# Three buffers for the query rows of an attention stage, released when a tile is scored

## The chip, the cores and the metric

The kernel runs on one core of a Trainium2 chip. The metric is the device time of one execution in microseconds. Before: a median of 2066.1 us over three runs (2063.37 to 2066.82).

## The reference

One transformer block over 4096 tokens of width 256, in float32:

```python
mod = (_silu(c) @ wmod).reshape(1, 6, 1, -1)      # sa, ca, ga, sb, cb, gb
h = _layernorm(x) * (1 + ca) + sa
x = x + ga * attention(h)                         # 16 heads of 16
h = _layernorm(x) * (1 + cb) + sb
x = x + gb * experts(h)                           # 8 experts, the top 2
...
mask = cols <= rows + 128
scores = einsum('bhqd,bhkd->bhqk', q, k) / sqrt(16)
attn = softmax(where(mask, scores, -inf))
out = einsum('bhqk,bhkd->bhqd', attn, v) @ Wo + bo
```

A query may see every key up to 128 positions behind its own, so late queries have many more keys than early ones.

## The kernel before

The stages run one after the other: layer norm, modulation and q, k, v (`attention_inputs`), a bound on each row's scores (`score_shifts`, `row_maxima`), attention (`attention`), the output projection and routing (`route`), and the experts (`experts`). The change touches `attention` alone, which lies from about 193 to 1285 us of the span.

Queries and keys were split into bfloat16 parts in an earlier stage and stand in device memory as `q_parts` and `k_parts`. `attention` loads them stacked, 99 rows deep, so that one bfloat16 product adds up the parts that a float32 score needs. One such load of queries or keys is `load_stack`: four DMAs, issued by SyncE (line 67 is the `dma_start` in it).

The work is cut in 4 groups of 4 heads, and each group in 8 tiles of 512 queries: 32 tiles, numbered r = 0 to 31, of which tile r belongs to group r // 8. All keys of a group (4096 x 4 heads, 3.2 MB) are held at once in one half of `k_rows`. The keys of the next group go to the other half.

A tile works through its keys in blocks of 128, for 4 heads each. The scores of these blocks are laid end to end and cut in chunks of up to 1536 columns. A tile with number t in its group has 3 blocks at the edge of the mask, of which only part counts (3072 columns in all, 2 chunks; the last tile of a group has 2560), and 4t + 2 full blocks of 4 x 512 columns. That makes 5 chunks (4.67 full ones) for tile 0 of a group, then 10, 16 (15.33), 21 (20.67), 26, 32, 37 and 42.

For each chunk:
- TensorE (`scores`, line 1009) writes the scores to one of two score buffers in PSUM, 12 matmuls for a chunk of full blocks and up to 56 for two edge chunks;
- ScalarE (line 1107) takes their exponentials into `probs`, a ring of six;
- GpSimd (line 1092) zeroes what lies beyond the mask, in edge chunks only;
- TensorE (`product`, line 1026) multiplies with v and adds to `ps_o`, two chunks behind (`LAG`).

At the end of a tile VectorE copies the sum out (line 1120) and TensorE transposes it (`transposes`, line 1038). The transposes of a tile stand in the program behind the scores of chunk 4 (`n == LAG + 1`) of the tile after it; only tile 0's stand in chunk 4 of tile 1, since there is nothing to transpose before. Then VectorE divides by the row sums (lines 1123, 1126). All of TensorE's instructions are written out, without a loop.

SyncE's program (`sync`) goes through the tiles in order. `q_rows` has two halves. For tile r it waits until tile r-2 has been transposed (line 983), issues the four loads, and waits until they have landed (`q_in`). Behind the queries of tile 3 of a group it issues the keys of the next group. TensorE waits for `q_in` ahead of the first scores of each tile.

Of the kernel before, what the change touches and what calls it, by code (L numbers as in the profile page):

```python
# [10 lines left out]
BF16 = mybir.dt.bfloat16  # L11
# [4 lines left out]
S = 4096  # L16
# [4 lines left out]
GH = 4  # L21
G = H // GH
NT = S // P
C = 512
NC = S // C
# [3 lines left out]
STACK = ROWS + 3  # L29
# [18 lines left out]
Q_TERM = [0, 1, 2, 0, 1, 0]  # L48

def stack_runs(order, rows=STACK):

    runs = []
    for term, part in enumerate(order + ([3] if rows == STACK else [])):
        n = HD if part < 3 else STACK - ROWS
        if runs and runs[-1][1] + runs[-1][2] == part * HD:
            runs[-1][2] += n
        else:
            runs.append([term * HD, part * HD, n])  # L60
    return runs

def load_stack(eng, to, parts, order, heads, tokens, done, rows=STACK):

    for row, of, n in stack_runs(order, rows):
        eng.dma_start(to[row:row + n], parts[of:of + n, heads, tokens]).then_inc(done, 16)
# [790 lines left out]
def attention(nc, dram, keep):  # L858

    with ExitStack() as ctx:  # L860
        def sb(name, shape, dt):
            return ctx.enter_context(nc.sbuf_tensor(name, shape, dt))
# [4 lines left out]
        def sem(name):  # L867
            return ctx.enter_context(nc.semaphore(name))
# [7 lines left out]
        TILE_COUNT = G * NC  # L876

        K_IN = 16 * len(stack_runs(K_TERM))
        Q_IN = 16 * len(stack_runs(Q_TERM))

        k_rows = keep["k_rows"]
        q_rows = sb("at_q_rows", [STACK, 2 * GH * C], BF16)
        probs = sb("at_probs", [P, RING, WIDE], F32)
        out_T = sb("at_out_T", [P, C], F32)
        inv = sb("at_inv", [P, CB, GH], F32)
# [5 lines left out]
        ps_t = psum("at_turn", [P, CB, P], F32)  # L891

        k_in = keep["k_in"]
        q_in = sem("at_q_in")
        ready = sem("at_ready")
        scored = sem("at_scored")
        exped = sem("at_exped")
# [4 lines left out]
        turned = sem("at_turned")  # L902
# [17 lines left out]
        def place(step, h):  # L920

            at = step[3] + h * step[4]
            return (step[2] + at // WIDE, at % WIDE) if step[2] == 2 else (step[2], at)
# [5 lines left out]
        def chunk_base(g, tile):  # L929
            return g * group_chunks + sum(chunks_of[:tile])  # L930
# [4 lines left out]
        def pieces(tile, n):  # L935

            return [(i, h, place(step, h)[1]) for i, step in enumerate(tiles[tile]) for h in range(GH)
                    if place(step, h)[0] == n]

        def chunk_width(tile, n):  # L940
            return sum(tiles[tile][i][4] for i, _, _ in pieces(tile, n))
# [22 lines left out]
        def masks_upto(g, tile, n):  # L964

            return (g * sum(sum(m) for m in masks_of) + sum(sum(m) for m in masks_of[:tile])
                    + sum(masks_of[tile][:n + 1]))
# [3 lines left out]
        @block.sync  # L971
        def _(sp):
            def load_keys(g):
                half = g % 2
                load_stack(sp, k_rows[:, half * GH * S:(half + 1) * GH * S].rearrange("r (h s) -> r h s", h=GH),
                           dram["k_parts"], K_TERM, slice(g * GH, (g + 1) * GH), slice(0, S), k_in)

            for r in range(TILE_COUNT):
                g, tile = r // NC, r % NC
                half = r % 2  # L980

                if r >= 2:
                    sp.wait_ge(turned, r - 1)
                load_stack(sp, q_rows[:, half * GH * C:(half + 1) * GH * C].rearrange("r (h s) -> r h s", h=GH),
                           dram["q_parts"], Q_TERM, slice(g * GH, (g + 1) * GH), slice(tile * C, (tile + 1) * C), q_in)
                sp.wait_ge(q_in, (r + 1) * Q_IN)
                if tile == 3 and g + 1 < G:

                    sp.wait_ge(k_in, (g + 1) * K_IN)
                    load_keys(g + 1)  # L990
            sp.wait_ge(k_in, G * K_IN)

        @block.tensor
        def _(pe):
            def scores(g, tile, n, c):

                if c >= 2:
                    pe.wait_ge(exped, c - 1 + 1)
                k_at, q_at = (g % 2) * GH * S, ((g * NC + tile) % 2) * GH * C
                for i, h, column in pieces(tile, n):  # L1000
                    kb, first, _, _, width = tiles[tile][i]
                    done = 0
                    while done < width:
                        at = column + done
                        part = min(width - done, C - at % C)
                        q = q_at + h * C + first + done
                        k = k_at + h * S + kb * P
                        for b in range(0, P, CT):
                            ins = nc.tensor.matmul(ps_s[b:b + CT, c % 2, at:at + part], k_rows[:, k + b:k + b + CT],  # L1009
                                                   q_rows[:, q:q + part], start=True, stop=True)  # L1010
                        done += part
                ins.then_inc(scored, 1)

            def product(g, tile, i):

                r = g * NC + tile
                if i == 0 and r > 0:
                    pe.wait_ge(out_read, r + 1)
                step = tiles[tile][i]
                kb, first, width = step[0], step[1], step[4]  # L1020
                if kb > tile * CB:
                    pe.wait_ge(masked, masks_upto(g, tile, place(step, GH - 1)[0]))
                for h in range(GH):
                    n, column = place(step, h)
                    slot = (chunk_base(g, tile) + n) % RING
                    ins = nc.tensor.matmul(ps_o[h * CT:h * CT + HD + 1, first:C], v[:, kb, g * GH + h, :],  # L1026
                                           probs[:, slot, column:column + width], start=i == 0, stop=False,
                                           skip_group_check=True)
                ins.then_inc(pv_done, 1)

            def transposes(r):

                pe.wait_ge(out_read, r + 2)

                if r > 0:
                    pe.wait_ge(normed, r)
                for j in range(CB):
                    ins = nc.tensor.transpose(ps_t[:, j, :], out_T[:, j * P:(j + 1) * P], ident[:])
                ins.then_inc(turned, 1)

            pe.wait_ge(ready, 2)

            for h in range(GH):
                nc.tensor.matmul(ps_o[h * CT:(h + 1) * CT, :], zeros[:], probs[:, 0, 0:C], start=True, stop=False,
                                 skip_group_check=True)

            pv = [0, 0, 0]

            def products(upto):

                while pv[0] < G:
                    g, tile, i = pv
                    if chunk_base(g, tile) + place(tiles[tile][i], GH - 1)[0] >= upto:
                        return
                    product(g, tile, i)
                    pv[2] += 1
                    if pv[2] == len(tiles[tile]):
                        pv[1:] = [tile + 1, 0]
                        if tile + 1 == NC:
                            pv[0:2] = [g + 1, 0]  # L1060

            turn = 0
            for c, (g, tile, n) in enumerate(order):
                if n == 0:
                    if tile == 0:
                        pe.wait_ge(k_in, (g + 1) * K_IN)
                    pe.wait_ge(q_in, (g * NC + tile + 1) * Q_IN)
                scores(g, tile, n, c)

                if n == LAG + 1 and c > LAG + 1:  # L1070
                    transposes(turn)
                    turn += 1
                products(c - LAG + 1)
            for upto in range(len(order) - LAG + 1, len(order) + 1):
                pe.wait_ge(exped, upto + 1)
                products(upto)
            transposes(turn)
# [820 lines left out]
def adaln_attention_experts(nc, dram):  # L1898
# [5 lines left out]
    with ExitStack() as outer:  # L1904
# [8 lines left out]
        with ExitStack() as inner:  # L1913
            kept(inner, "ident_bf", [P, P], BF16)
            kept(inner, "mask_qk", [P, P], BF16)
            keep["k_in"] = inner.enter_context(nc.semaphore("k_in"))
            kept(inner, "too_wide", [1, 1], I32)
            kept(inner, "v", [P, NT, H, HD + 1], F32)
            attention_inputs(nc, dram, keep)

            kept(inner, "k_rows", [STACK, 2 * GH * S], BF16)
            score_shifts(nc, dram, keep)
            row_maxima(nc, dram, keep)
            attention(nc, dram, keep)
# [36 lines left out]
```

## Time and profile before

| | |
|---|---|
| median of 3 runs | 2066.1 us (2063.37 to 2066.82) |
| profiled execution, its own time | 2067.55 us |
| its span in the profile | 2065.8 us |
| TensorE matmul, busy | 1828.7 us (89%) |
| ScalarE, busy | 1337.1 us (65%) |
| VectorE, busy | 466.4 us (23%) |
| GpSimd, busy | 290.1 us (14%) |
| TensorE's granted clock, mean | 0.93 of full speed |

The span is the time between the first and the last instruction that the profile has. PE is TensorE's matmuls and PEld its weight loads, which overlap them; ACT is ScalarE, DVE VectorE, POOL GpSimd, SP SyncE (SPq is what it issues). Idle time is put down to whatever released the engine. "issue" is idle time for which the profile shows no releaser.

### The profile page before, as it was taken

What the parts mean: (1) busy time and instruction counts of PE and PEld (TensorE: products, weight loads), DVE (VectorE), ACT (ScalarE), POOL (GpSimd) and SP (SyncE); (2) the same over time, 40 slices, a digit from 0 to 9 for tenths busy, and PEclk for the clock granted to TensorE, in tenths of its full rate; (3) what the DMA queues carried; (4) which work ended last, traced back from release to release, by engine and by line L of the source; (5) the groups of instructions that cost most, each with busy time, mean ns of one, the idle gap of its engine ahead of it and who ended that gap; (6) DMA issues with size and microseconds to landing.
All of it is one profiled execution on the core that took longest, in us unless ns stands there. A gap on an engine that the chain in (4) does not pass through costs nothing. (4 is left out here: it accounts for less than half of the span.)

```text
span 2065.8 us, 47120 instructions
## 1 busy us (share of the span) xinstructions
PE 1828.7 (89%) x18425; PEld 949.3 (46%) x18426; DVE 466.4 (23%) x1368; ACT 1337.1 (65%) x1649; POOL 290.1 (14%) x333
## 2 busy tenths in 40 slices
PE   4944999999999999999999998664599999999995
PEld 3832333333333333333333332554376767666673
DVE  4954000000000000000000000445133333333331
ACT  3723999998899989999899998222233333333331
POOL 1000101001000010000111000356112121212111
PEclk8975999999999999999999999765799999999998
DMA  4464400003100003000000000962412122122223
GB/s 138 155 158 101 88 10 10 10 10 66 40 10 10 10 17 81 18 9 10 15 20 18 10 2 10 347 247 83 122 31 34 33 33 33 33 33 33 33 33 97
DMA packets 84274, 116.10 MB, mean 56 GB/s; under 512 B 9484, under 2 KB 76108, under 8 KB 83532
## 3 DMA queue, kind: packets, MB, share of 16 engines
q1 hardware_dynamic: 67064, 90.97, 15.5%
q0 software_dynamic: 13296, 17.80, 5.0%
q10 hardware_dynamic: 3760, 5.03, 0.9%
q8 instruction: 126, 2.06, 0.4%
q14 instruction: 28, 0.23, 0.0%
HBM read 73.03 MB, written 40.74 MB: 55 GB/s over the span
## 5 line engine op out<-in xcount | busy, mean ns | idle before, releaser
L1107 ACT ACTIVATE at_probs<-at_scores 128x1536 f32<-128x1536 f32 (+2 forms) x756 | 1023.4, 1436 | 62.7 <-PE at_scores L1009 57.4
L1009 PE MATMUL at_scores<-at_q_rows,kept_k_rows 99*32 99x512 bf16 (+3 forms) x9920 | 621.1, 363 | 38.3 <-ACT at_probs L1107 16.9
L1026 PE MATMUL at_out<-at_probs,kept_v 128*17 128x512 f32 (+3 forms) x4832 | 587.9, 565 | 5.0 <-DVE at_out_T L1120 4.9
L1009 PEld LDWEIGHTS at_scores<-at_q_rows,kept_k_rows 99*32 99x32 bf16 x9920 | 239.6, 97 | 564.3 <-ACT at_probs L1107 342.3
L1814 ACT ACTIVATE ex_hT<-ex_ps_hT,kept_b 128x128 f32<-128x128 f32 x568 | 154.2, 383 | 376.0 <-PE ex_ps_hT L1771 376.0
L1779 PE MATMUL ex_ps_y<-kept_w,ex_hT 128*128 x1136 | 258.7, 381 | 2.4 <-ACT ex_hT L1814 2.4
L1760 PE MATMUL ex_ps_h<-kept_w,ex_xT 128*128 x568 | 259.9, 601 | 0.9 <-DVE ex_xT L1829 0.9
L1120 DVE COPY at_out_T<-at_out 128x512 f32<-128x512 f32 x32 | 22.1, 692 | 972.1 <-PE at_out L1026 972.1
L1092 POOL TENSOR_SCALAR_AFFINE_SELECT at_probs<-at_probs 128x512 f32<-128x512 f32 (+2 forms) x156 | 83.0, 541 | 1014.7 <-ACT at_probs L1107 1013.3
L1779 PEld LDWEIGHTS ex_ps_y<-kept_w,ex_hT 128*128 128x128 f32 x1136 | 211.7, 191 | 28.6 <-issue 2.7
L1026 PEld LDWEIGHTS at_out<-at_probs,kept_v 128*17 128x17 f32 x4832 | 127.9, 98 | 130.3 <-DVE at_out_T L1120 19.9
L1739 POOL DMA_INDIRECT sums<-ex_y,ex_answer_to x71 | 110.7, 1560 | 486.9 <-DVE ex_y L1871 486.9
L1760 PEld LDWEIGHTS ex_ps_h<-kept_w,ex_xT 128*128 128x128 f32 x568 | 104.2, 194 | 105.8 <-issue 105.8
L1853 DVE COPY ex_h<-ex_ps_h 128x512 f32<-128x512 f32 x71 | 49.2, 692 | 229.5 <-PE ex_ps_h L1760 229.5
L1771 PE MATMUL ex_ps_hT<-kept_ident,ex_h 128*128 128x128 f32 x568 | 74.5, 275 | 0.0
L1353 POOL DMA_INDIRECT queue<-rt_xs,rt_row_int x64 | 65.6, 1026 | 56.5 <-DVE rt_row_int L1585 39.5
L1771 PEld LDWEIGHTS ex_ps_hT<-kept_ident,ex_h 128*128 128x128 f32 x568 | 67.3, 142 | 7.0
L1829 DVE TENSOR_SCALAR ex_xT<-ex_ps_x,kept_mod_cols 128x128 f32<-128x128 f32 x144 | 51.9, 403 | 21.3 <-PE ex_ps_x L1750 21.3
L1392 PE MATMUL rt_ps_o<-rt_wo,rt_aT 128*128 128x256 f32 x128 | 45.5, 533 | 9.1 <-ACT rt_aT L1463 9.1
L1750 PE MATMUL ex_ps_x<-kept_ident,ex_x_tile 128*128 128x128 f32 x144 | 28.1, 277 | 28.5 <-DMA ex_x_tile<-queue 24.7
L1750 PEld LDWEIGHTS ex_ps_x<-kept_ident,ex_x_tile 128*128 128x128 f32 x144 | 20.5, 144 | 66.2 <-issue 61.6
L1811 ACT COPY ex_h<-ex_ps_h 128x512 f32<-128x512 f32 x71 | 45.0, 634 | 4.2 <-PE ex_ps_h L1760 4.2
(220 smaller groups left out, 963.0 us busy)
## 6 DMA issues: line engine op xcount, KB each, us to landing
kept_w<-in_W SPq DMA_DIRECT2D x16, 1024.0 KB, 11.3
ex_x_tile<-queue SPq DMA_DIRECT2D x72, 129.5 KB, 2.1
k_parts<-kparts SPq DMA_DIRECT2D x8, 768.0 KB, 3.7
q_parts<-qparts SPq DMA_DIRECT2D x8, 768.0 KB, 3.7
at_q_rows<-q_parts SPq DMA_DIRECT2D x32, 192.0 KB
kept_k_rows<-k_parts SPq DMA_DIRECT2D x4, 1120.0 KB
x_rows<-in_x SPq DMA_DIRECT2D x4, 1024.0 KB, 13.9
kept_k_rows<-k_parts SPq DMA_DIRECT2D x8, 512.0 KB
```

What stands on the lines that cost most here:

```text
L1009: ins = nc.tensor.matmul(ps_s[b:b + CT, c % 2, at:at + part], k_rows[:, k + b:k + b + CT], q_rows[:, q:q + part], start=True, stop=True)
L1026: ins = nc.tensor.matmul(ps_o[h * CT:h * CT + HD + 1, first:C], v[:, kb, g * GH + h, :], probs[:, slot, column:column + width], start=i == ...
L1092: nc.gpsimd.affine_select(out=part, in_=part, compare_op=ALU.is_ge, fill=0.0, base=0, pattern=pattern, channel_multiplier=-1).then_inc(mas ...
L1107: nc.scalar.activation(probs[:, c % RING, 0:width], ps_s[:, c % 2, 0:width], ACT.Exp).then_inc(exped, 1)
L1353: pool.indirect_dma_start(dram["queue"], bass.IndirectOffsetOnAxis(ap=row_int[:, u, j, i:i + 1], axis=0), xs[:, u, j, :], None).then_inc(s ...
L1739: pool.indirect_dma_start(dram["sums"], bass.IndirectOffsetOnAxis(ap=answer_to[:, tile:tile + 1], axis=0), y[:, tile % 2, :], None, comput ...
L1760: ins = nc.tensor.matmul(ps_h[i][:], xT[:, k, :], w1[:, bass.ds(e, 1), k, i * C:(i + 1) * C].rearrange("p a f -> p (a f)"), start=k == 0, ...
L1771: ins = nc.tensor.transpose(ps_hT[:, f, :], h[:, f * P:(f + 1) * P], ident[:])
L1779: ins = nc.tensor.matmul(ps_y[u][:, 0:D], hT[:, f, :], w2[:, bass.ds(e, 1), f, :].rearrange("p a d -> p (a d)"), start=f == 0, stop=f == F ...
L1814: nc.scalar.activation(hT[:, f, :], ps_hT[:, f, :], ACT.Relu, bias=b1[:, bass.ds(e * FF + f, 1)]).then_inc(rectified, 1)
L1829: ins = nc.vector.tensor_scalar(xT[:, k, :], ps_x[:, k * P:(k + 1) * P], mod_cols[:, 6 + k:7 + k], mod_cols[:, 4 + k:5 + k], ALU.mult, ALU ...
L1853: nc.vector.tensor_copy(h[:, C:2 * C], ps_h[1][:]).then_inc(h_copied[1], 1)
```

## The change

`q_rows` gets three parts in place of two, each with a semaphore of its own. SyncE refills a part as soon as the tile that used it has all its scores (`scored` has reached the number of chunks up to and with tile r-3), no longer when it is transposed, and does not wait for a load to land before it goes on. At the end it waits for all loads once.

```diff
-        q_rows = sb("at_q_rows", [STACK, 2 * GH * C], BF16)
+        Q_BUFFERS = 3
+        q_rows = sb("at_q_rows", [STACK, Q_BUFFERS * GH * C], BF16)
...
-        q_in = sem("at_q_in")
+        q_in = [sem(f"at_q_in_{u}") for u in range(Q_BUFFERS)]
...
                 g, tile = r // NC, r % NC
-                half = r % 2
-
-                if r >= 2:
-                    sp.wait_ge(turned, r - 1)
-                load_stack(sp, q_rows[:, half * GH * C:(half + 1) * GH * C].rearrange("r (h s) -> r h s", h=GH),
-                           dram["q_parts"], Q_TERM, slice(g * GH, (g + 1) * GH), slice(tile * C, (tile + 1) * C), q_in)
-                sp.wait_ge(q_in, (r + 1) * Q_IN)
+                u = r % Q_BUFFERS
+
+                if r >= Q_BUFFERS:
+                    done = r - Q_BUFFERS + 1
+                    sp.wait_ge(scored, chunk_base(done // NC, done % NC))
+                load_stack(sp, q_rows[:, u * GH * C:(u + 1) * GH * C].rearrange("r (h s) -> r h s", h=GH),
+                           dram["q_parts"], Q_TERM, slice(g * GH, (g + 1) * GH), slice(tile * C, (tile + 1) * C),
+                           q_in[u])
                 if tile == 3 and g + 1 < G:
 
                     sp.wait_ge(k_in, (g + 1) * K_IN)
                     load_keys(g + 1)
             sp.wait_ge(k_in, G * K_IN)
+            for u in range(Q_BUFFERS):
+                sp.wait_ge(q_in[u], Q_IN * len(range(u, TILE_COUNT, Q_BUFFERS)))
...
-                k_at, q_at = (g % 2) * GH * S, ((g * NC + tile) % 2) * GH * C
+                k_at, q_at = (g % 2) * GH * S, ((g * NC + tile) % Q_BUFFERS) * GH * C
...
-                    pe.wait_ge(q_in, (g * NC + tile + 1) * Q_IN)
+                    r = g * NC + tile
+                    pe.wait_ge(q_in[r % Q_BUFFERS], (r // Q_BUFFERS + 1) * Q_IN)
```

## Rows read from the trace of the kernel before

**Rows 1.** The page, costliest groups: busy us, mean ns | idle before.
```profile
L1107 ACT ACTIVATE at_probs<-at_scores 128x1536 f32<-128x1536 f32 (+2 forms) x756 | 1023.4, 1436 | 62.7 <-PE at_scores L1009 57.4
```

**Rows 2.** Waits, attention stage, TensorE's and SyncE's: us, times, longest.
```profile
PE at_scores L1009 <- DMA at_q_rows<-q_parts: 12.1, 4, 3.9
...
SPq L983 <- PE at_turn L1038: 853.4, 27, 56.4
```

**Rows 3.** Timeline of TensorE: start us, us [idle before], tile 0 and tile 9.
```profile
203.94 1.07 PE L1009 MATMUL at_scores<-at_q_rows,kept_k_rows 99*32 99x512 bf16 x8
...
474.74 2.75 PE L1009 MATMUL at_scores<-at_q_rows,kept_k_rows 99*32 99x384 bf16 x56 [3.88 <-DMA at_q_rows<-q_parts]
```

**Rows 4.** Timeline, the transposes in tiles 8 to 10 and 12, and likewise.
```profile
469.43 0.66 PE L1038 MATMUL at_turn<-kept_ident,at_out_T 128*128 128x128 f32 x4
483.12 0.65 PE L1038 MATMUL at_turn<-kept_ident,at_out_T 128*128 128x128 f32 x4
497.83 0.66 PE L1038 MATMUL at_turn<-kept_ident,at_out_T 128*128 128x128 f32 x4
555.14 0.66 PE L1038 MATMUL at_turn<-kept_ident,at_out_T 128*128 128x128 f32 x4
...
745.09 0.66 PE L1038 MATMUL at_turn<-kept_ident,at_out_T 128*128 128x128 f32 x4
759.14 0.66 PE L1038 MATMUL at_turn<-kept_ident,at_out_T 128*128 128x128 f32 x4
773.84 0.66 PE L1038 MATMUL at_turn<-kept_ident,at_out_T 128*128 128x128 f32 x4
827.75 0.66 PE L1038 MATMUL at_turn<-kept_ident,at_out_T 128*128 128x128 f32 x4
...
1017.72 0.66 PE L1038 MATMUL at_turn<-kept_ident,at_out_T 128*128 128x128 f32 x4
1029.96 0.66 PE L1038 MATMUL at_turn<-kept_ident,at_out_T 128*128 128x128 f32 x4
1044.67 0.66 PE L1038 MATMUL at_turn<-kept_ident,at_out_T 128*128 128x128 f32 x4
1096.23 0.66 PE L1038 MATMUL at_turn<-kept_ident,at_out_T 128*128 128x128 f32 x4
```

**Rows 5.** Timeline of TensorE at its three idle times called issue.
```profile
249.68 0.61 PE L1009 MATMUL at_scores<-at_q_rows,kept_k_rows 99*32 99x512 bf16 x7 [0.29 <-issue]
...
521.27 1.04 PE L1009 MATMUL at_scores<-at_q_rows,kept_k_rows 99*32 99x512 bf16 x7 [2.93 <-issue]
...
794.82 0.40 PE L1009 MATMUL at_scores<-at_q_rows,kept_k_rows 99*32 99x512 bf16 x4 [1.98 <-issue]
```

**Rows 6.** Timeline of SyncE: the key loads for groups 1, 2 and 3.
```profile
231.76 2.50 SPq L67 DMA_DIRECT2D kept_k_rows<-k_parts  x4
...
503.41 1.61 SPq L67 DMA_DIRECT2D kept_k_rows<-k_parts  x4
...
779.21 1.61 SPq L67 DMA_DIRECT2D kept_k_rows<-k_parts  x4
```

**Rows 7.** The page, DMA queues: packets, MB, share of 16 engines.
```profile
q8 instruction: 126, 2.06, 0.4%
```

**Rows 8.** Windows: us, PE, PEld, DVE, ACT, POOL busy, clock, DMA share, GB/s.
```profile
222.50:223.00 0.50, 0.50 (x15) 0.17 (x8) 0.00 (x0) 0.50 (x2) 0.09 (x1) 1.00 0.15 33
...
492.00:492.50 0.50, 0.50 (x17) 0.22 (x13) 0.00 (x0) 0.50 (x2) 0.00 (x0) 1.00 0.11 33
...
518.50:519.00 0.50, 0.00 (x0) 0.00 (x0) 0.17 (x1) 0.50 (x1) 0.47 (x1) 1.00 0.18 33
...
768.00:768.50 0.50, 0.50 (x16) 0.20 (x12) 0.00 (x0) 0.50 (x2) 0.00 (x0) 1.00 0.12 33
```

**Rows 9.** Windows, the stretch behind the idle time that ends at 521.27.
```profile
520.00:530.00 10.00, 8.69 (x91) 3.86 (x94) 0.68 (x2) 4.88 (x4) 0.29 (x1) 0.66 0.38 118
```

**Rows 10.** Windows, from tile 9's wait to the next idle time called issue.
```profile
470.86:519.50 48.64, 42.49 (x641) 16.89 (x642) 3.44 (x7) 39.45 (x29) 7.60 (x14) 0.93 0.40 75
```

## The prediction

> **What bounds the kernel now.** I first read the waits of the attention stage (195 to 1285 us of the span), because the change touches nothing else. ScalarE's exponentials are the largest group of the page, 1023.4 us [rows 1], and TensorE keeps pace with them. Two waits bear on the change [rows 2]: SyncE stands 853.4 us for transposes, which costs nothing while the next tile's queries are already in, and TensorE's score matmuls stand four times, 12.1 us in all, for query rows. The timeline at one of these places [rows 3] shows why. The loads of tile 9 (the second tile of head group 1) can go out only behind the transposes of tile 7, which run from 469.43 to 470.09 [rows 4]. Those transposes stand in chunk 4 of tile 8, which is its last, so the load begins when it is needed. TensorE resumes at 474.74, 4.65 us later, with 3.88 us of nothing before. The other two large waits are the same place in groups 2 and 3; the fourth is the start at 193 us.
>
> What such a stall costs is read from the starts of the transposes, which stand at a fixed place, chunk 4 of each tile (in tiles with number 0 in their group too, except the very first). From tile 8 to tile 9 it takes 483.12 - 469.43 = 13.69 us, in group 2 14.05, in group 3 12.24 [rows 4]. Undisturbed, I get it from other intervals: tile 1 is 10 chunks long and the interval that crosses it takes 14.71 us, so the 4.67 chunks of tile 0 take 6.9; an interval without a stall over tiles 2 and 3 of group 3, 1096.23 - 1044.67 = 51.56 us for 15.33 + 20.67 = 36 chunks, gives 6.7. ScalarE's mean instruction of 1.436 us [rows 1] gives 6.7 too. I take 7.0, with 6.5 and 7.6 as ends. So the three stalls cost 13.69 + 14.05 + 12.24 - 21.0 = 19.0 us (17.2 to 20.5), more than the 10.8 us of waiting, since ScalarE also refills and TensorE's granted clock is down afterwards.
>
> A second kind of stall matters more for judging the change. TensorE stands 2.93 us at 521.27 and 1.98 us at 794.82, with no semaphore as cause, and 0.29 us at 249.68 [rows 5]. Each lies 15.6 to 17.9 us behind the issue of a key load for the next group, at 503.41, 779.21 and 231.76 [rows 6]: 521.27 - 503.41 = 17.86, 794.82 - 779.21 = 15.61, 249.68 - 231.76 = 17.92. The queue named instruction moved 2.06 MB in 126 packets, 16.3 KB each [rows 7]; in stretches of 0.5 us these are the lone 33 GB/s (16.5 KB), one per 8.5 to 9.5 us throughout attention, and one lands at 518.5 to 519 while TensorE is idle [rows 8]. 
>
> **The change part by part.** *Three buffers and the earlier release.* The load of tile r no longer waits for transposes of tile r-2 but for the last scores of tile r-3. Tile 9 is loaded during tile 7, 50 us early; tiles 17 and 25 likewise. All three query stalls go: -19.0 us. No other tile comes near: the shortest other tile is 10 chunks, 14.7 us, against 4.65 us from release to use.
>
> *SyncE's wait for landing goes.* At the start twelve loads go out back to back instead of four. Tile 0's four are still first in the queue and the other eight behind them, so the price lies between 0 and what sharing with two more such loads could add, some 3 us (tile 9's load took 4.65 us alone); I take 0.3, since the order of issue speaks for the low end.
>
> *The key loads move, because they stand behind tile 3's query load on SyncE.* This is a moved step of 4 DMAs and 3.2 MB. Before, it followed the transposes of tile 1 of its group; now it follows the last scores of tile 0. For group 1 these end at 203.94 + 1.07 = 205.0 [rows 3]; four issues take 1.61 us [rows 6], so the queries of tile 3 are out at 206.7 and the keys start at 206.8 in place of 231.76. For group 2, tile 8's last scores stand just ahead of the transposes at 469.43: keys at 471.2 in place of 503.41. For group 3 (745.09) keys at 746.9 in place of 779.21. The keys are needed two hundred us later, so landing is no matter. Query loads queued behind them (tile 4 is needed three tiles on, some 66 us) are none either. The old late instruction blocks at 521.27 and 794.82 vanish: -8.1 us, and 0.7 for the one at 249.68 (a 0.29-us wait; bounds 0.3 to 0.7, by the row of 2.35 for 1.98), together -8.8.
>
> But the new places can have their own. The first block lands 15.6 to 17.9 us behind the issue of keys whenever it was asked for inside the transfer. I take 1.3 us as the delay from crossing into a block to the landing of the next packet, an estimate (TensorE stops at 518.34 and the lone packets stand 9.2 us apart on the mean, 492.2 plus three times that less 518.34 being 1.5; I shade it down). Then TensorE crosses into new blocks at packet minus 1.3:
> - Group 1's keys: usable 222.4 to 224.7; the crossing is 222.7 - 1.3 = 221.4 [rows 8]. Late by 1.0 to 3.3 us.
> - Group 2's keys: usable 486.8 to 489.1; the crossing that was at 492.2 - 1.3 = 490.9 comes 6.7 us earlier (tile 9's stall is gone), at 484.2. Late by 2.6 to 4.9.
> - Group 3's keys: usable 762.5 to 764.8; 768.2 - 1.3 = 766.9, less 7.0, is 759.9. Late by 2.6 to 4.9.
>
> Priced by the nearest rows, 2.35 for the first and 5.75 for each of the others, this gives back 13.9 us. A lower value comes from the other clock, that of the block's own request one crossing (9.2 us) ahead of the stall: the three blocks were usable 9.5, 12.1 and 11.2 us behind it, which makes the new ones late by 0.3 to 2.9 us each, at worst as dear as the 5.75 row and at best as the 0.7 above. Bounds: nothing for all three if the delay falls under 9.2 us; above, 3.3 + 4.9 + 4.9 plus 2.8 us of low clock each (5.75 - 2.93), 21.5.
>
> The row shows a late instruction block with TensorE idle 2.93 us [rows 5]. The Trainium skill (Runtime: NRT & Kernel Launch, Instruction fetch mechanics) says that the sequencer fetches the next 16 KiB through a queue of its own while it executes the current one, and that the cost is mostly hidden; by it the 13.9 would be 0 and the stalls at 521 and 794 would not be there, so this trace differs. The Trainium skill (DMA: Bandwidth & Descriptors, Queues, rings and completion order) has each DMA engine alternate between queues a packet at a time; by that a fetch is served by its own request time, which is the lower value.
>
> **The sum** against the profiled execution, 2067.55 us: -19.0 - 8.8 + 13.9 + 0.3 = -13.6, so 2053.9. The median of the runs shown is 2066.1, 1.45 lower, and the same difference gives 2052.5. All stages after attention only shift.
>
> **The rivals.** *A: instruction blocks are in time in the new places.* Then -27.5 + 0 = 2038.6. For it: one of the three old cases cost only 0.29 us of waiting, so a shift of a microsecond decides. Against it: 9.5 to 12.1 us from request to use are all over the 9.2 that there are, and the new requests stand as early in the transfer (3.8 to 5.4 us behind the keys' issue) as the two worse old ones (5.7 and 4.4). Partial relief is likelier than full. Chance 0.15.
>
> *B: one block earlier is caught as well, and the kernel is slower.* Between TensorE's wait at 470.86 and the stall at 518.35 it ran 641 + 642 = 1283 instructions [rows 10], and in that stretch packets landed for five blocks (before 475, near 483, 492, 501, and the late one), some 256 each, so a block begins right at tile 9's first instructions, at 470.9; its successor is asked for there, and in group 3's case some 40 instructions ahead of the wait, near 745.7. Keys now go out at 471.2 and 746.9. If this request waits for the keys too, it is usable at 487 to 489, while the crossing after it is 9.2 before 484.2, at 475.0: a stall of 12 to 14 us twice, instead of the 2.6 to 4.9 that I counted. Then 2 x 9.2 = 18 us on my sum, 2070.9. It decides when the request is made later than the first key DMA reaches the queue, a margin of 0.3 to 1.2 us. Against it: in the trace the block at this place landed inside tile 9's query load (no lone packet stands apart from it, and the interval over tile 9 is 1.4 us longer than that over tile 25, where no block is due), so a fetch that is asked for at the same time as a load gets through. Chance 0.08.
>
> *C: the query stalls return.* Were the loads late for another reason (the queue held by 3.2 MB of keys), a tile after the keys would wait. Tile 4 follows them by 50 us against 20 us of transfer. Or the time saved at the stall is not on the end's path; the intervals of [rows 4] contradict it. If so, no change, 2066. Chance 0.02.
>
> **How the numbers follow.** My forecast, with three late blocks more or less, has 0.75; its own range is 2045 to 2061 (17.2 + 8.4 - 21.5 - 1 = 3 us gained at the worst, 21 with half of the new stalls absent). For 8 in 10 I add rival A's end: 2038 to 2060. What a measurement here can tell from no change is 0.2%, 4.1 us: 2062 to 2070.2. Faster: 0.15 + 0.73 = 0.88. Within: 0.02 of the forecast, 0.02 of C and 0.03 of B, 0.07. Slower: 0.05, from B.
>
> **What the profile will show.** Right: transposes of tiles 8 to 9, 16 to 17, 24 to 25 about 7.0 us apart; no wait for query rows but the start's; keys issued near 207, 471 less what shifts, and 32 us ahead of before; idle of TensorE with no releaser some 15.6 to 17.9 us behind each key issue, and none at the old places. Intervals over tiles 10 and 11 (16 and 21 chunks) then 51.6 in every group. Wrong: such idle is missing (A), or it is over 10 us (B), or the interval stays at 13 (C). The granted clock would hold at full through a 2-us stall and fall after a 3-us one; if it doesn't fall, the late blocks cost some 5 us less.

## The result, and the profile after

The change takes 2060.05 us in the median of 8 runs (2055.77 to 2061.9); the kernel before, beside it, 2065.69 us (2063.37 to 2068.19). The ratio is 0.9968, with a 95% interval of 0.9958 to 0.9979: faster by 0.32%, or 6.6 us (the two medians differ by 5.6). The profiled execution took 2059.94 us, its span is 2058.1 us, against 2067.55 and 2065.8.

The waits of the attention stage after (us in total, times, longest). Compare [rows 2]: SyncE now stands for scores, not for transposes (first line). The second line is ScalarE's wait for scores. The third is TensorE's: leaving out its many short waits for ScalarE, the largest idle time ahead of its score matmuls has no releaser.
```profile
SPq L67 <- PE at_scores L1013: 867.1, 29, 56.4
...
ACT at_probs L1112 <- PE at_scores L1013: 50.2, 71, 4.2
...
PE at_scores L1013 <- issue: 10.2, 3, 4.2
```

The timeline of TensorE after (start us, us, idle time ahead): its first scores, and all idle times called issue of over 0.3 us, to be held against [rows 3] and [rows 5].
```profile
197.19 1.47 PE L1013 MATMUL at_scores<-at_q_rows,kept_k_rows 99*32 99x384 bf16 x24 [1.50 <-DMA at_q_rows<-q_parts]
...
225.08 0.39 PE L1013 MATMUL at_scores<-at_q_rows,kept_k_rows 99*32 99x256 bf16 x5 [2.73 <-issue]
...
493.39 1.36 PE L1013 MATMUL at_scores<-at_q_rows,kept_k_rows 99*32 99x128 bf16 x25 [3.27 <-issue]
...
763.33 0.61 PE L1013 MATMUL at_scores<-at_q_rows,kept_k_rows 99*32 99x128 bf16 x5 [4.15 <-issue]
```

The timeline of SyncE after: the key loads, to be held against [rows 6].
```profile
206.88 2.16 SPq L67 DMA_DIRECT2D kept_k_rows<-k_parts  x4
...
474.77 1.61 SPq L67 DMA_DIRECT2D kept_k_rows<-k_parts  x4
...
745.41 1.61 SPq L67 DMA_DIRECT2D kept_k_rows<-k_parts  x4
```

The query waits at tiles 9, 17 and 25 are gone; only the start's is left. The idle times called issue moved with the keys: 225.08 - 206.88 = 18.2, 493.39 - 474.77 = 18.6 and 763.33 - 745.41 = 17.9 us behind their issue. There are still three, and they are longer than the three of before.

The prediction read such idle times as late blocks: a block is some 256 of TensorE's instructions, and it is late when it is not there at the moment TensorE needs it. The trace bears this out. The lines of the DMA queue named q8 instruction in the change (packets, MB, share), first from 744.5 to 764 us, then from 760.3 to 760.5:
```profile
q8 instruction: 1, 0.02, 0.4%
...
q8 instruction: 1, 0.02, 43.4%
```
In these 19.5 us the queue moved one packet (two in the same stretch of before). It started at 760.39, and TensorE resumed at 763.33. In all 21 idle times of this kind in this document a packet of 16 KB of that queue starts 2.7 to 3.0 us before TensorE resumes.

The transposes after, the places of [rows 4] (start us, us):
```profile
212.36 0.65 PE L1042 MATMUL at_turn<-kept_ident,at_out_T 128*128 128x128 f32 x4
...
231.44 0.66 PE L1042 MATMUL at_turn<-kept_ident,at_out_T 128*128 128x128 f32 x4
...
473.00 0.65 PE L1042 MATMUL at_turn<-kept_ident,at_out_T 128*128 128x128 f32 x4
...
480.56 0.66 PE L1042 MATMUL at_turn<-kept_ident,at_out_T 128*128 128x128 f32 x4
...
501.64 0.66 PE L1042 MATMUL at_turn<-kept_ident,at_out_T 128*128 128x128 f32 x4
...
553.21 0.66 PE L1042 MATMUL at_turn<-kept_ident,at_out_T 128*128 128x128 f32 x4
...
743.19 0.66 PE L1042 MATMUL at_turn<-kept_ident,at_out_T 128*128 128x128 f32 x4
...
750.76 0.66 PE L1042 MATMUL at_turn<-kept_ident,at_out_T 128*128 128x128 f32 x4
...
772.60 0.66 PE L1042 MATMUL at_turn<-kept_ident,at_out_T 128*128 128x128 f32 x4
...
1014.14 0.66 PE L1042 MATMUL at_turn<-kept_ident,at_out_T 128*128 128x128 f32 x4
...
1021.71 0.66 PE L1042 MATMUL at_turn<-kept_ident,at_out_T 128*128 128x128 f32 x4
...
1036.42 0.66 PE L1042 MATMUL at_turn<-kept_ident,at_out_T 128*128 128x128 f32 x4
```

From these, and from the like lines that are not shown, interval by interval (tile 0's means the transposes that stand in the chunks of tile 0, and so on):

| interval (group 0, 1, 2, 3) | before | after |
|---|---|---|
| tile 0's to tile 1's | -, 13.69, 14.05, 12.24 | -, 7.56, 7.57, 7.57 |
| tile 1's to tile 2's | 14.70, 14.71, 14.70, 14.71 | 19.08, 21.08, 21.84, 14.71 |
| tile 2's to tile 4's | 52.23, 57.31, 53.91, 51.56 | 51.57, 51.57, 51.56, 51.56 |
| first to last of the stage | 1070.06 | 1062.01 |

Nothing else moved: wherever no stall lies, an interval repeats to 0.01 us. The first line gained 39.98 - 22.70 = 17.3 us, the third 0.66 + 5.74 + 2.35 = 8.8, and the second lost 4.4 + 6.4 + 7.1 = 17.9 us.

The price of the late blocks is more than the waiting. Windows after (us, busy time of PE, PEld, DVE, ACT, POOL, clock, DMA share, GB/s) around the three:
```profile
220.00:230.00 10.00, 7.17 (x104) 3.84 (x104) 0.69 (x1) 5.58 (x4) 2.38 (x4) 0.83 0.56 151
...
490.00:500.00 10.00, 6.73 (x74) 3.25 (x65) 0.52 (x1) 3.78 (x3) 2.38 (x4) 0.66 0.49 133
...
760.00:770.00 10.00, 6.67 (x73) 3.46 (x77) 0.00 (x0) 3.33 (x3) 1.86 (x3) 0.66 0.50 140
```
The granted clock averages 0.83, 0.66 and 0.66, so after all three idle times TensorE ran for a while at 1.2 GHz in place of 2.4, and ScalarE was busy for only a third to somewhat over a half of the 10 us.

### The profile page after: what moved, and what is told of

It reads as the page before. It is cut to its first block and busy times, and to the rows that moved or that the text cites. A ratio compares the mean times of both kernels' runs of the same rounds, so it can differ in the third digit from the quotient of the medians.

```text
span 2058.1 us, 47091 instructions
## 1 busy us (share of the span) xinstructions
PE 1825.8 (89%) x18425; PEld 948.7 (46%) x18426; DVE 465.4 (23%) x1368; ACT 1336.0 (65%) x1649; POOL 290.5 (14%) x333
```

## The experiments

Times are medians with the kernel before run beside them. "Stage" is the time from the first to the last transposes in the profiled execution. It leaves out all other stages, and it repeats far better than the whole. The kernel before took 2065.69 to 2070.58 us in the four series, so kernels of different series are compared by their ratio to it or by their stage, not by their times.

| kernel | us | before beside it | ratio (95%) | stage, us |
|---|---|---|---|---|
| the kernel before | 2065.69 | | | 1070.06 |
| the change | 2060.05 | 2065.69 | 0.9968 (0.9958 to 0.9979) | 1062.01 |
| e1, keys at the old place | 2055.16 | 2069.75 | 0.9928 (0.9914 to 0.9941) | 1051.53 |
| e3, two buffers | 2057.19 | 2069.75 | 0.9940 (0.9921 to 0.9959) | 1061.27 |
| e4, keys by head | 2041.9 | 2069.75 | 0.9864 (0.9847 to 0.9881) | 1044.06 |
| e6, no key loads | 2040.36 | 2069.75 | 0.9857 (0.9840 to 0.9874) | 1044.12 |
| e5, keys cut at 32 rows | 2055.7, one run | 2068.2 | | 1059.30 |
| e7, keys 3 chunks earlier | 2060.82 | 2068.2 | 0.9965 (0.9951 to 0.9979) | 1061.74 |
| e8, keys by two heads | 2039.64 | 2068.2 | 0.9859 (0.9842 to 0.9875) | 1044.06 |
| e9, before, keys by head | 2057.42 | 2068.2 | 0.9948 (0.9929 to 0.9967) | 1059.80 |
| e11, keys 2 chunks later | 2064.31 | 2070.58 | 0.9959 (0.9942 to 0.9975) | 1062.76 |
| e10, two buffers, keys by two heads | 2042.1 | 2070.58 | 0.9864 (0.9842 to 0.9887) | 1044.06 |

### e1: the query part of the change alone

```diff
                 u = r % Q_BUFFERS
 
+                if tile == 3:
+                    sp.wait_ge(turned, r - 1)
                 if r >= Q_BUFFERS:
...
                 if tile == 3 and g + 1 < G:
 
+                    sp.wait_ge(q_in[u], (r // Q_BUFFERS + 1) * Q_IN)
                     sp.wait_ge(k_in, (g + 1) * K_IN)
                     load_keys(g + 1)
```

> The change, but the queries of tile 3 of each group again wait for the transposes of tile 1 and for landing, so that the keys for the next group go out where they did before the change. My theory: the change gained 17.3 us at the query waits and 8.8 at the old late instruction blocks, and gave 17.9 back at the new ones. Here the query waits are gone and the old late blocks are back at their old cost: 2065.7 - 17.3 = 2048.4 us. Rival 1 (the time given back comes from the early query loads, not from the place of the keys): 2060, as the change. Rival 2 (the query stalls were worth only what the change gained in all): 2059.

Measured: ratio 0.9928, 14.9 us less than before, where 17.3 were expected (a ratio of 0.9916, just inside the interval). Both rivals put it at about the change's ratio of 0.9968, outside the interval. The timeline of TensorE in e1:
```profile
251.07 0.61 PE L1016 MATMUL at_scores<-at_q_rows,kept_k_rows 99*32 99x512 bf16 x7 [0.84 <-issue]
...
516.23 0.61 PE L1016 MATMUL at_scores<-at_q_rows,kept_k_rows 99*32 99x512 bf16 x7 [2.61 <-issue]
...
781.79 0.61 PE L1016 MATMUL at_scores<-at_q_rows,kept_k_rows 99*32 99x512 bf16 x7 [1.68 <-issue]
```
The old late blocks are back in the very places of [rows 5]: TensorE stops 22.15, 20.52 and 18.99 us behind the transposes that stand in tile 2 of the group, against 22.15, 20.51 and 18.99 before. The query waits are gone. The stage is 18.5 us shorter than before: 17.3 from the queries, and 7.5 in place of 8.8 for the old blocks. The early key loads that came with the change cost the difference to it, 1062.01 - 1051.53 = 10.5 us of stage time. Both rivals are out.

### e4 and e8: the next group's keys in four or two transfers

```diff
-            def load_keys(g):
...
+            def load_keys(g, h):
+                at = ((g % 2) * GH + h) * S
+                load_stack(sp, k_rows[:, at:at + S].rearrange("r (h s) -> r h s", h=1),
+                           dram["k_parts"], K_TERM, slice(g * GH + h, g * GH + h + 1), slice(0, S), k_in)
...
-                if tile == 3 and g + 1 < G:
+                if 3 <= tile < 3 + GH and g + 1 < G:
+                    sp.wait_ge(k_in, K_IN + (g * GH + tile - 3) * K_IN)
+                    load_keys(g + 1, tile - 3)
...
```
This is e4. In e8 `load_keys` takes two heads, and the condition is `tile in (3, 5)`.

> The change with the next group's keys loaded one head at a time, behind the queries of tiles 3, 4, 5 and 6: four transfers of 0.8 MB some 15 to 30 us apart in place of one of 3.2 MB. My theory (an instruction block waits for the keys that are in the DMA queues, at most some 5 us for 0.8 MB, and has 9.2 us to come): no idle time called issue over 0.3 us, 2060 - 17.9 = 2042 us. Rival 1 (any key DMA in flight delays a block by 10 us or more, whatever its length): up to twelve late blocks of 1 to 4 us, 2060 to 2090. Rival 2 (the idle time has nothing to do with keys): 2060, idle times as in the change.

> The change with the next group's keys in two transfers of 1.6 MB (two heads each), behind the queries of tiles 3 and 5. By the wait for the keys' rounds to pass (half as many) a block lands some 8 us behind the issue at most and is usable by 10.5 us, against 9.2 us between blocks: idle times of 0 to 1 us, about 2043 us. If the delay does not depend on the length of the transfer: six idle times of 2 to 4 us, 2070 or more.

Measured: ratios 0.9864 and 0.9859; all waits of TensorE's score matmuls that e4 has left (us, times, longest) are these:
```profile
PE at_scores L1012 <- ACT at_probs L1111: 16.9, 88, 0.3
...
PE at_scores L1012 <- DMA at_q_rows<-q_parts: 1.6, 1, 1.6
```
No idle time called issue is among them. The transposes of e4 run without a stall, 7.57 us over tile 9 and then 14.70:
```profile
468.73 0.66 PE L1041 MATMUL at_turn<-kept_ident,at_out_T 128*128 128x128 f32 x4
...
476.30 0.66 PE L1041 MATMUL at_turn<-kept_ident,at_out_T 128*128 128x128 f32 x4
...
491.00 0.66 PE L1041 MATMUL at_turn<-kept_ident,at_out_T 128*128 128x128 f32 x4
```
The same bytes in shorter pieces cost nothing: 1.6 MB at once is short enough, 3.2 MB is not. In e8 an instruction packet inside each of the six transfers still starts 6.3 to 8.3 us behind the keys' issue, against 15.0 to 15.9 in the change: half the bytes, about half the delay, and the blocks are in time.

### e6: no key loads for groups 1 to 3

```diff
-                if tile == 3 and g + 1 < G:
+                if False:
...
-                k_at, q_at = (g % 2) * GH * S, ((g * NC + tile) % Q_BUFFERS) * GH * C
+                k_at, q_at = 0, ((g * NC + tile) % Q_BUFFERS) * GH * C
```

> The change with the key loads for groups 1 to 3 left out; every group uses group 0's keys, the same number and shape of instructions. My theory: the whole price of the key loads is the late instruction blocks, 2060 - 17.9 = 2042 us, and no idle time called issue over 0.3 us. Rival (the idle times come from the instructions themselves, at a place where the block is crossed after a wait): 2060.

Measured: ratio 0.9857, stage 1044.12 us, and no idle time called issue. This is the floor, and e4, e8 and e10 stand on it (1044.06). The whole price of the key loads was the late blocks: 17.9 us in the change, 8.8 before.

### e9: the kernel before, with only its keys cut by head

The edit is e4's, made to the kernel before.

> The kernel before the change with only its key loads cut by head, one behind the queries of each of tiles 3 to 6. My theory: the late instruction blocks (0.7 + 5.8 + 2.4 us) go and the three query waits stay: 8.8 us less than before, ratio 0.9957. Rival (the key transfers cost through something else, such as the query loads queued behind them): no gain, or a loss as the small transfers stand ahead of more query loads.

Measured: ratio 0.9948 (expected 0.9957, inside the interval). The timeline of TensorE in e9 has the query waits of before, and no idle time called issue:
```profile
473.70 1.47 PE L1008 MATMUL at_scores<-at_q_rows,kept_k_rows 99*32 99x384 bf16 x24 [3.73 <-DMA at_q_rows<-q_parts]
...
743.85 1.47 PE L1008 MATMUL at_scores<-at_q_rows,kept_k_rows 99*32 99x384 bf16 x24 [3.63 <-DMA at_q_rows<-q_parts]
...
1013.14 1.27 PE L1008 MATMUL at_scores<-at_q_rows,kept_k_rows 99*32 99x384 bf16 x45 [3.02 <-DMA at_q_rows<-q_parts]
```
The stage lost 10.3 us: 8.8 of late blocks, and 1.5 because the query stalls came out a little shorter in this execution (14.01 + 13.67 + 10.78 in place of 39.98; behind the third, the granted clock averages 1.00 over 10 us here and 0.84 before). The two costs are separate, and each can be taken away alone.

### e3 and e10: is the third buffer needed?

e3 is the change with `Q_BUFFERS = 2` and `if tile == 2 and g + 1 < G:` for the keys. e10 has `Q_BUFFERS = 2` on e8.

> The change with two query buffers in place of three, each refilled when its tile is scored; the keys are put behind tile 2's queries so that they go out at the same point as in the change, after the scores of tile 0. My theory (the release point does it, not the third buffer: with two, tile 9 is loaded when tile 7 is scored, a tile of 5 chunks or some 7 us ahead of its use, against 4.65 us that a load took): 2060 us, as the change, and no wait for query rows but the first. Rival (the third buffer is needed, the load takes longer beside the keys): three waits of 3 to 4 us return, 2072 to 2078.

> The keys in two transfers of 1.6 MB with two query buffers only, refilled when a tile is scored. With tile 3's queries released one tile later than with three buffers, the keys go out behind tile 1's scores. My theory (neither the third buffer nor the place of the keys matters once the transfers are short): ratio to before 0.986 as with three buffers, no wait for query rows but the first, no idle time called issue over 0.3 us. Rival (some blocks are late again, since these transfers meet other blocks): ratio 0.988 to 0.992.

Measured: e3's stage is 1061.27 us, within 0.8 of the change's; e10's is 1044.06, its ratio 0.9864. Neither has a wait for query rows but the start's. e3's ratio, 0.9940, came out below the change's 0.9968, but in another series; their stages agree. The third buffer adds nothing. What frees the queries in time is the point of release, the last scores of a tile. SyncE's wait for landing, which the change also dropped, was not put back by itself at the three places. But in the trace of before it did not hold the late load: tile 9's queries were issued at 470.16, right behind the transposes that ended at 470.09.

### e5: the last key DMA cut in two

```diff
-                load_stack(sp, k_rows[:, half * GH * S:(half + 1) * GH * S].rearrange("r (h s) -> r h s", h=GH),
-                           dram["k_parts"], K_TERM, slice(g * GH, (g + 1) * GH), slice(0, S), k_in)
+                to = k_rows[:, half * GH * S:(half + 1) * GH * S].rearrange("r (h s) -> r h s", h=GH)
+                for row, of, n in stack_runs(K_TERM, ROWS) + [[ROWS, PARTS, STACK - ROWS]]:
+                    sp.dma_start(to[row:row + n], dram["k_parts"][of:of + n, g * GH:(g + 1) * GH, :]).then_inc(k_in, 16)
...
```

> The change with the last key DMA (35 rows of 99, in the trace sent as rounds of 28 packets) cut in one of 32 rows and one of 3, so that all rounds but the last carry 64 packets as the earlier ones do. In the change the late instruction blocks land behind the fourth round of 64, some 15.5 us behind the issue of the keys. Theory 1 (a block waits until the DMA engine that carries it has no keys left): now there are six full rounds of 3.6 us, the block lands 20 to 22 us behind the issue and the idle times grow to 7 to 9 us each, about 2075 us in all. Theory 2 (a block lands 9 to 11 us behind its own request whatever is left in the queues): idle times of 2.7 to 4.2 us as in the change, 2060 us.

Measured, the timeline of TensorE in e5, its keys issued at 208.81, 476.15 and 743.72:
```profile
226.20 0.39 PE L1014 MATMUL at_scores<-at_q_rows,kept_k_rows 99*32 99x256 bf16 x5 [3.28 <-issue]
...
494.76 0.78 PE L1014 MATMUL at_scores<-at_q_rows,kept_k_rows 99*32 99x128 bf16 x25 [3.26 <-issue]
...
761.78 0.61 PE L1014 MATMUL at_scores<-at_q_rows,kept_k_rows 99*32 99x128 bf16 x5 [4.15 <-issue]
```
These are 17.4, 18.6 and 18.1 us behind the issue, as in the change. The 20 to 22 us of theory 1 did not come: a block does not wait until all keys are through. In e5 packets of keys still start 19.9 to 20.4 us behind the issue, when TensorE has resumed. (The trace has the keys as packets of 32 KB, 16 to a round and 7 in the last DMA's rounds, not 64 and 28.) The one run of e5 took 2055.7 us. Its stage is 2.7 us shorter than the change's, since behind its idle time of 3.26 us the granted clock stayed at full.

### e7 and e11: the keys earlier or later

In e7 the keys go out ahead of tile 3's queries, behind `sp.wait_ge(scored, chunk_base(g, 1) - 3)`. In e11 `sp.wait_ge(scored, chunk_base(g, 1) + 2)` stands ahead of the keys and behind tile 3's queries.

> The change with the keys sent 3 chunks (some 4 us) earlier, behind the second chunk of scores of tile 0 and ahead of tile 3's queries. This puts one more instruction block inside the transfer, the one that is asked for at tile 9's start (and tile 1's). If a late block becomes usable 18 us behind the issue of the keys, it is needed 10 us behind it, idle 7 to 9 us at each of the three places, 32 us or more against the 17.9 of the change: about 2075 us, slower than before the change (rival B of the prediction). If it becomes usable some 12 us behind its own request: idle 3 to 6 us each, 2062 to 2068. If keys in flight are no cause: 2060.

> The change with the keys sent 2 chunks (some 2.8 us) later, behind the second chunk of scores of tile 1. The blocks that come late in the change are asked for 2 to 7 us behind the keys' issue there, and still inside the transfer here. If such a block becomes usable some 18 us behind the issue of the keys (17.4 to 18.6 in the change and in the runs with the keys cut at 32 rows and sent 3 chunks earlier), the idle times grow by the shift, from 2.7, 3.3 and 4.2 to some 5.5, 6 and 7 us, and the time by 8 us against the change, to about 2068. If it becomes usable 10 to 13 us behind its own request, the idle times stay within 0.5 us of the change's, and so does the time, 2060.

Measured, the timeline of SyncE and TensorE in e7:
```profile
201.06 1.72 SPq L67 DMA_DIRECT2D kept_k_rows<-k_parts  x4
...
218.87 0.81 PE L1013 MATMUL at_scores<-at_q_rows,kept_k_rows 99*32 99x512 bf16 x9 [2.89 <-issue]
...
468.48 1.71 SPq L67 DMA_DIRECT2D kept_k_rows<-k_parts  x4
...
486.76 0.62 PE L1030 MATMUL at_out<-at_probs,kept_v 128*17 128x256 f32 x3 [4.96 <-issue]
...
739.41 1.61 SPq L67 DMA_DIRECT2D kept_k_rows<-k_parts  x4
...
757.25 0.62 PE L1013 MATMUL at_scores<-at_q_rows,kept_k_rows 99*32 99x512 bf16 x4 [6.07 <-issue]
```
and of TensorE in e11, whose keys were issued at 208.39, 477.89 and 747.38:
```profile
226.93 0.39 PE L1013 MATMUL at_scores<-at_q_rows,kept_k_rows 99*32 99x256 bf16 x5 [3.77 <-issue]
...
496.04 0.78 PE L1013 MATMUL at_scores<-at_q_rows,kept_k_rows 99*32 99x128 bf16 x25 [3.81 <-issue]
...
765.44 0.61 PE L1013 MATMUL at_scores<-at_q_rows,kept_k_rows 99*32 99x128 bf16 x5 [4.86 <-issue]
```
In e7 other blocks are late: in group 2 TensorE stops at 757.25 - 6.07 = 751.2, in the change at 763.33 - 4.15 = 759.2, with the tiles of both within 0.6 us of each other. The two blocks are needed 8 us apart, and so asked for about 8 us apart (the request itself is not in the trace; this takes it to be made one block ahead, as the prediction did). Both are usable 17.8 to 17.9 us behind the issue of their keys, and their packets start 14.9 and 15.0 us behind it. So the time is counted from the keys, not from the request. My figures for e7 were off all the same. The blocks that are late there are needed 11.8 to 14.9 us behind the issue, not the 10 that I had worked out, so the idle times were 2.9, 5.0 and 6.1 and not 7 to 9. They cost 17.7 us, as much as those of the change, and the time is the same. Neither forecast for e7, 2075 or 2062 to 2068, came true.

e11 moved the issue by less than meant (against the tile's work 0.7, 1.0 and 0.6 us, since tile 3's four query issues stand ahead in either case), and the idle times grew by 1.0, 0.5 and 0.7 us. It fits a count from the keys, but the 2068 us expected for it did not come, and shifts this small do not tell the two readings apart; e7 does.

## Why the prediction was right, and where its sizes were off

**The query stalls** went, all three, as predicted. Their term was 19.0 us and is 17.3. The undisturbed interval is 7.57 us, where I took 7.0 by a share of chunks (bounds 6.5 to 7.6, so it lies at the very end). I had counted the 4.67 chunks of tile 0. But from the transposes in its last chunk to those in chunk 4 of tile 1 TensorE goes through the first five chunks of tile 1, all full: half of the 10 chunks that take 14.71 us, or 7.36. The two edge chunks of a tile are among these five, which may be the rest; no run shows that apart.

**The start.** I allowed 0.3 us for twelve loads in place of four. From the issue at 193.00 to the first scores it took 4.19 us, against 4.02 before: 0.2 us. The other landing waits had cost nothing that shows: apart from the start and the three stalls TensorE never waited for query rows before ([rows 2], four times in all).

**The old late blocks** went, 8.8 us as predicted.

**The new late blocks** came at the three places forecast, late by 2.7, 3.3 and 4.2 us, inside 1.0 to 3.3, 2.6 to 4.9 and 2.6 to 4.9. Here is the term that was mis-sized: I priced them at 2.35 + 5.75 + 5.75 = 13.9 us, and they cost 4.4 + 6.4 + 7.1 = 17.9. The row of 2.35 us that I took for the first belongs to an idle time of 1.98 us, after which the clock had held; at 2.73 us it fell. (That it falls behind a 3-us idle time held in the change, but not in e5 and e7: see the last section.) The four us missing here, the 1.7 at the query stalls and the 0.3 of the start, which lies ahead of the stage, turn the forecast of -13.6 into -17.3 - 8.8 + 17.9 = -8.2, which is the stage's 8.05 us. The whole measured 6.6 by the ratio (4.3 to 8.7).

That the idle times fell inside their ranges was in part luck. Against the transposes that stand in tile 0 (in group 0, tile 1), the blocks were needed 1.1, 2.3 and 1.2 us later than I had worked out from packets less 1.3 us, and the delay was 18.2, 18.6 and 17.9 us, at or beyond the upper end of my 15.6 to 17.9. Two errors met.

So the way and the mechanism were right, and the size was not: the gain forecast was about double that measured, and the median of 2060.05 lies at the very end of the range of 2038 to 2060. Nor did my own worst case support that end: a gain of 3 us is 2063, not the 2061 that I wrote.

**Rival A** (no late blocks) did not come true; its gain, 27.5 us, is what e4, e8 and e10 reach when the keys are cut (28 to 29 by their ratios). **Rival B** (one block earlier is caught too) did not come true either, but its mechanism is real: e7, with the keys 6 us earlier, catches an earlier block. Even then the idle time was 6.1 us at most and the kernel no slower than the change. The 12 to 14 us of rival B did not come up in any run; whether keys earlier still would bring them is untested. **Rival C** is out by the intervals.

**From when the delay counts.** The prediction weighed a delay from the keys' issue (15.6 to 17.9 us) against one from the block's request. In the change, e1, e3, e5, e7 and e11, eighteen late blocks in all, TensorE resumes 15.6 to 18.6 us behind the issue, and all but one 17.4 to 18.6; e7 settles it for the keys' issue. By the Trainium skill (DMA: Bandwidth & Descriptors, Queues, rings and completion order) a DMA engine turns from queue to queue after each packet, which would let a block in soon after its request. No run here shows that for blocks asked for inside a transfer of 3.2 MB; for them the measured delay stands. By the Trainium skill (Runtime: NRT & Kernel Launch, Instruction fetch mechanics) the fetch of the next block is mostly hidden. That agrees with every stretch of attention without a key load, where no idle time of TensorE's matmuls called issue is over 0.3 us, and with transfers of 0.8 and 1.6 MB, but not with those of 3.2 MB.

What stays open is why it is some 18 us. The trace gives the last 2.7 to 3.0 of them, from the start of the block's packet to TensorE. The packet itself starts 14.5 to 15.9 us behind the keys' issue, in two of the 21 cases 12.7 and 12.9, each time only once a fourth round of the keys' packets has begun. That it waits in the DMA engines behind the keys is inferred from this; e5 shows only that the length of the last part of the transfer does not matter, and e4 and e8 that half of it or less does no harm.

## What to carry to other kernels

Release a buffer at its last reader: here two buffers released so do as well as three, so the 17.3 us did not need the third. When a wait is taken out of a queue, look at what else stands in that queue, as here the keys that moved forward by 25 us in group 0 and by 32 us in the others, against the transposes in tile 0 (in group 0, tile 1), and cost 9 to 10.5 us more than where they were. In this kernel, whose instructions are written out, a long transfer also delayed the instructions themselves. Look for idle time called issue behind a long load, and if it is there, cut the load: pieces of 1.6 MB, whose last packets end 12 to 13 us behind the issue, did no harm, where 3.2 MB took 24 to 26 us. With that, this kernel is 1.4% faster than before.

## What the runs showed of the hardware that was not expected

- With 3.2 MB of loads issued in one go, TensorE stood idle until 15.6 to 18.6 us behind the issue (21 cases with the three of before), whichever block was due; with 1.6 MB in one go there was none in 12 transfers (e8 and e10).
- The length of an idle time did not by itself say whether the granted clock fell, between 2.6 and 3.3 us. It fell behind 2.61 us in e1 and stayed at full behind 2.89 us in e7 and 3.26 us in e5; all from 3.27 us up, in all runs, brought it down. What a stall cost was the idle time plus what the clock lost behind it: its shortfall over the next 10 us, times 10 us. The lines of the windows from before, e1, e5 and e7:
```profile
521.27:531.27 10.00, 9.96 (x105) 4.26 (x108) 0.68 (x2) 6.15 (x5) 0.29 (x1) 0.70 0.30 88
...
516.23:526.23 10.00, 9.95 (x119) 4.25 (x122) 0.68 (x2) 7.37 (x6) 0.29 (x1) 0.83 0.41 120
...
494.76:504.76 10.00, 9.86 (x153) 4.58 (x157) 1.37 (x3) 8.32 (x6) 2.03 (x4) 1.00 0.43 61
...
218.87:228.87 10.00, 9.88 (x161) 4.80 (x164) 0.00 (x0) 8.99 (x7) 1.06 (x2) 1.00 0.43 136
```

| late block that ends at | idle, us | clock, next 10 us | idle + lost | cost, by intervals |
|---|---|---|---|---|
| before, 521.27 | 2.93 | 0.70 | 5.9 | 5.7 |
| e1, 516.23 | 2.61 | 0.83 | 4.3 | 4.2 |
| e5, 494.76 | 3.26 | 1.00 | 3.3 | 3.5 |
| e7, 218.87 | 2.89 | 1.00 | 2.9 | 2.9 |
| the change, 225.08 | 2.73 | 0.83 | 4.4 | 4.4 |
| the change, 493.39 | 3.27 | 0.70 | 6.3 | 6.4 |
| the change, 763.33 | 4.15 | 0.72 | 7.0 | 7.1 |

- The attention stage repeats to 0.1 us between kernels (1044.06, 1044.06, 1044.06, 1044.12), while the rest of the span differed by up to 11 us between profiled executions (993.4 in e8, 1004.3 in e1) though its instructions are the same. So an effect of some us in one stage is better read from that stage's intervals than from whole times.
